# Fetching six of 767 gathered edge tiles row by row from the sync engine instead of with GpSimd's indirect DMAs

### What is the reference?

```python
h = relu(layernorm(x))                                   # [6250, 256]
xf = layernorm(h @ ntm_w.T + ntm_b, norm_g, norm_b)      # [6250, 128], per node
cat = concatenate((xf[src], xf[dst], rbf @ rtm_w.T + rtm_b))
z = layernorm(cat @ l1_w.T + l1_b, ln_g, ln_b)           # [106250, 128], per edge
m = gelu(z) @ l2_w.T + l2_b
x + segment_sum(m, dst) @ mtn_w.T
```

### What does the change do?

Six tiles of edges lose their indirect DMA: the last tile of groups 37, 53, 69, 85 and 101 (128 edges each), and tile 6 of group 103, which holds the last ten edges. SyncE fetches their P rows one by one, each with a DMA of 512 bytes whose address it reads into a register. It does sixteen rows in every pair from pair 10 on, behind that pair's edge loads and ahead of its x unit; the ten rows come in pair 50. The rows land in the part of `x_v` that held the x rows of the first virtual group (16), which is free by then; their indices are loaded there too, in pair 10, by six DMAs of one index per edge. VectorE adds such a tile to `pre_ps` in an instruction of its own (128x128), after one of 128x384 (or of 128x256 in group 103) for the rest of the half group. The semaphore counts that the gathers reach are lowered to match.

```diff
@@ -87,6 +87,15 @@
           for k in range(len(VIRTUAL)) for work, i, p, place in PART_PLACES}
 RELU_PAIRS = {CADENCE * k + p: 4 * k + p for k in range(len(VIRTUAL)) for p in range(4)}
 STAT_TILES = 3
+
+
+ROWS_A_PAIR, ROWS_FROM = 16, 10
+ROW_TILES = [(2 * p + 1, GT - 1) for p in range(ROWS_FROM + P // ROWS_A_PAIR, PAIRS - 1, P // ROWS_A_PAIR)]
+ROW_TILES.append(((REAL_TILES - 1) // GT, (REAL_TILES - 1) % GT))
+LEFT_OVER = EDGES - (REAL_TILES - 1) * P
+ROW_COUNTS = [P] * (len(ROW_TILES) - 1) + [LEFT_OVER]
+assert LEFT_OVER <= ROWS_A_PAIR and ROWS_FROM > VIRTUAL[0] // 2 and len(ROW_TILES) <= GT
+assert not {g for g, _ in ROW_TILES} & set(VIRTUAL) and all(t >= HALF for _, t in ROW_TILES)
 assert NODES + WIN <= TABLE_ROWS and WINDOWS * WIN <= TABLE_ROWS
 
 RSQRT_MAGIC = 0x5F3759DF
@@ -173,6 +182,7 @@
         ssum = sb("ssum", [P, 2, 3 * GT])
         nt = sb("nt", [P, 3, 3 * GT])
         gel = sb("gel", [P, 2, GT, FEAT])
+        row_s, row_i = x_v[:, 0:GT, 0:FEAT], x_v[0:1, 0:GT, FEAT:2 * FEAT].bitcast(I32)
         acc_u = x_v[:, 0, 0:2 * UNIT].rearrange("p (s n) -> p s n", s=2)
         x_u = sb("x_u", [UNIT, 4, HID])
         out_u = sb("out_u", [UNIT, 4, HID])
@@ -279,6 +289,8 @@
         all_src_in = sem("all_src_in")
         v_src_in = sem("v_src_in")
         x_v_in = [sem(f"x_v_in{k}") for k in range(len(VIRTUAL))]
+        row_i_in = sem("row_i_in")
+        row_in = [sem(f"row_in{j}") for j in range(len(ROW_TILES))]
         v_stat = sem("v_stat")
         v_var = sem("v_var")
         v_norm = sem("v_norm")
@@ -393,11 +405,12 @@
             for u in range(UNITS - 2, UNITS):
                 unit(u, u % 2)
 
-        def gathered_by(g, results):
+        def gathered_by(g, a, results):
 
             if not results:
                 return HALF * slot_loaded(g // 2, g // 2 % 2)
-            return 16 * HALF * sum(n not in VIRTUAL for n in range(g % 4, g + 1, 4))
+            by_row = sum(n % 4 == g % 4 and n <= g for n, t in ROW_TILES) if a == 1 else 0
+            return 16 * (HALF * sum(n not in VIRTUAL for n in range(g % 4, g + 1, 4)) - by_row)
 
         def parts_done(p, place):
 
@@ -423,6 +436,33 @@
             sp.dma_start(src_s[:, par, :], src[bass.ds(p, 1), :, :].rearrange("a p t -> (a p) t"))\
               .then_inc(src_in[par], 16)
 
+        def row_sources(sp, j):
+
+            g, t = ROW_TILES[j]
+            with nc.allow_non_contiguous_dma(reason="one index per edge"):
+                sp.dma_start(row_i[:, j, 0:ROW_COUNTS[j]],
+                             src[g // 2:g // 2 + 1, 0:ROW_COUNTS[j], g % 2 * GT + t:g % 2 * GT + t + 1]
+                             .rearrange("a p t -> (a t) p")).then_inc(row_i_in, 16)
+
+        def rows(sp, p):
+
+            n = ROWS_A_PAIR * (p - ROWS_FROM)
+            j, first = divmod(n, P)
+            if n < 0 or j >= len(ROW_TILES) or first >= ROW_COUNTS[j]:
+                return
+            if n == 0:
+                sp.wait_ge(sum_ready, 2 * VIRTUAL[0] + 2)
+                for tile in range(len(ROW_TILES)):
+                    row_sources(sp, tile)
+                sp.wait_ge(row_i_in, 16 * len(ROW_TILES))
+            for row in range(first, min(first + ROWS_A_PAIR, ROW_COUNTS[j]), ROWS_A_PAIR // 2):
+                last = min(row + ROWS_A_PAIR // 2, ROW_COUNTS[j])
+                _, starts = nc.values_load_multi_w_load_instructions(
+                    row_i[:, j, row:last], engines=[mybir.EngineType.SP], min_val=0, max_val=NODES - 1)
+                for k, start in enumerate(starts):
+                    sp.dma_start(row_s[row + k:row + k + 1, j, :], p_table[bass.ds(start, 1), :])\
+                      .then_inc(row_in[j], 16)
+
         def pass_sync(sp, results=False):
 
             def loads(g, h, warm):
@@ -445,6 +485,8 @@
                             for a in range(2):
                                 sp.wait_ge(gathered[1 - par][h][a], HALF * slot_loaded(p - 1, 1 - par))
                     sources(sp, p + 1, 1 - par)
+                if results:
+                    rows(sp, p)
                 if results and later(p, UNIT_LAG):
                     load_x_unit(sp, p - UNIT_LAG, 1 - par, 0)
                 if results and later(p, UNIT_LAG + 2):
@@ -475,7 +517,7 @@
 
                     pool.sem_inc(gather_turn, 1)
                     for t in range(GT):
-                        if last and g * GT + t >= REAL_TILES:
+                        if last and g * GT + t >= REAL_TILES or results and (g, t) in ROW_TILES:
                             continue
                         pool.indirect_dma_start(
                             out=gath[:, par, h, t, :], out_offset=None, in_=p_table,
@@ -545,12 +587,21 @@
                 for a in range(2):
                     t = slice(a * HALF, (a + 1) * HALF)
                     unread = EDGE_TILES - REAL_TILES if isinstance(p, int) and (p, h, a) == (PAIRS - 1, 1, 1) else 0
+                    by_row = [i for n, i in ROW_TILES if results and a == 1 and n == g]
+                    if by_row:
+                        t = slice(a * HALF, by_row[0])
                     dve.wait_ge(gathered[par][h][a],
-                                (gathered_by(g, True) if results else HALF * slot_loaded(p, par)) - 16 * unread)
-                    nc.vector.tensor_tensor(
+                                (gathered_by(g, a, True) if results else HALF * slot_loaded(p, par)) - 16 * unread)
+                    ins = nc.vector.tensor_tensor(
                         z[:, par, h, t, :],
                         pre_ps[:, h, :].rearrange("p (t f) -> p t f", t=GT)[:, t, :],
-                        gath[:, par, h, t, :], ALU.add).then_inc(sum_ready, 1)
+                        gath[:, par, h, t, :], ALU.add)
+                    for i in by_row:
+                        j = ROW_TILES.index((g, i))
+                        dve.wait_ge(row_in[j], 16 * ROW_COUNTS[j])
+                        ins = nc.vector.tensor_tensor(
+                            z[:, par, h, i, :], pre_ps[:, h, i * FEAT:(i + 1) * FEAT], row_s[:, j, :], ALU.add)
+                    ins.then_inc(sum_ready, 1)
 
             def root_step(done, n, first, count, out_of):
 
@@ -1045,7 +1096,7 @@
                     for a in range(2):
 
                         unread = EDGE_TILES - REAL_TILES if par == h == a == 1 else 0
-                        pool.wait_ge(gathered[par][h][a], gathered_by(GROUPS - 4 + 2 * par + h, True) - 16 * unread)
+                        pool.wait_ge(gathered[par][h][a], gathered_by(GROUPS - 4 + 2 * par + h, a, True) - 16 * unread)
                         pool.dma_reset(range(gathered[par][h][a].num, gathered[par][h][a].num + 1))
                         pool.sem_clear(gathered[par][h][a])
             pool.sem_inc(gathers_reset, 1)
```

### What does the profiler show before the change?

One profiled execution on the slowest core, in us unless ns is written; L12 is line 12 of the kernel. 1 busy time (PEld: TensorE's weight loads), 2 busy tenths in 40 slices (PEclk: granted clock), 3 DMA queues, 4 the chain that ended last, 5 costly groups with the idle time before them and its releaser, 6 DMA issues.

```text
span 1077.4 us, 21423 instructions
## 1 busy us (share of the span) xinstructions
PE 865.7 (80%) x5667; PEld 794.1 (74%) x5667; DVE 894.3 (83%) x3360; ACT 651.2 (60%) x2573; POOL 789.0 (73%) x845
## 2 busy tenths in 40 slices
PE   4896798868888878888898888788888788777774
PEld 2675797767777778887787778688888677767663
DVE  5778688888988997998898899799889789868873
ACT  3884576556675667666667566666666646454441
POOL 7776777777777777777777777777777777777760
PEclk9998668787986896788778688878778866866765
DMA  9867323323333333333333333333333333332320
GB/s 233 260 193 209 85 79 86 83 83 84 89 84 86 88 89 85 87 88 87 86 88 87 83 90 90 84 84 89 90 85 89 86 86 88 87 86 80 83 73 21
DMA packets 85545, 105.36 MB, mean 98 GB/s; under 512 B 27044, under 2 KB 67640, under 8 KB 85416
## 3 DMA queue, kind: packets, MB, share of 16 engines
q0 software_dynamic: 27616, 58.71, 21.1%
q1 hardware_dynamic: 56696, 45.01, 14.2%
q10 hardware_dynamic: 1104, 0.18, 0.1%
HBM read 90.95 MB, written 12.88 MB: 96 GB/s over the span
## 4 chain that ended last, share of the span: by engine, by line
POOL 56%; issue 20%; DVE 11%; DMA 2%; PE 1%; ACT 1%; DVEq 1%; POOLq 0%; ACTq 0%
POOL gath L480 56%; DVE z L615 3%; DVE z L601 2%; DMA gath<-p_table,src_all 1%; PE agg_ps L918 1%; DVE z L550 1%; DVE nt L572 1%; DVE onehot L497 1%; DVE nt L570 1%; DVE nt L568 1%; ACT gel L768 0%; DVEq L504 0%; DVE nt L565 0%; DVE diag L521 0%; DMA p_table<-gel 0%
## 5 line engine op out<-in xcount | busy, mean ns | idle before, releaser
L480 POOL DMA_INDIRECT gath<-p_table,src_all x767 | 724.1, 944 | 236.7 <-issue 231.4
L918 PE MATMUL agg_ps<-onehot,gel 128*128 128x80 f32 x1664 | 258.5, 313 | 92.6 <-ACT gel L786 87.7
L918 PEld LDWEIGHTS agg_ps<-onehot,gel 128*128 128x128 f32 x1664 | 239.2, 223 | 119.1 <-issue 71.0
L768 ACT ACTIVATE gel<-z 128x128 f32<-128x128 f32 x832 | 244.8, 299 | 68.5 <-DVE z L550 53.7
L786 ACT ACTIVATE gel<-z 128x512 f32<-128x512 f32 x208 | 129.2, 628 | 239.2 <-DVE z L601 237.2
L911 PE MATMUL pre_ps<-win_q,edge_t 128*128 128x128 f32 x1664 | 254.1, 320 | 15.1 <-ACT edge_t L753 7.3
L911 PEld LDWEIGHTS pre_ps<-win_q,edge_t 128*128 128x128 f32 x1664 | 245.5, 235 | 18.7 <-ACT edge_t L753 9.8
L615 DVE SCALAR_TENSOR_TENSOR z<-z,nt,agg_ps 128x128 f32<-128x128 f32 x832 | 255.0, 341 | 2.1 <-issue 0.2
L550 DVE TENSOR_TENSOR z<-pre_ps,gath 128x512 f32<-128x512 f32 x192 | 125.3, 683 | 96.4 <-DMA gath<-p_table,src_all 86.9
L768 ACT ACTIVATION_READ_ACCUMULATOR gel<-z 128x1 f32 x832 | 158.7, 191 | 0.0
L601 DVE TENSOR_TENSOR z<-z,agg_ps 128x512 f32<-128x512 f32 x208 | 142.8, 687 | 3.7
(11 more groups left out here) (126 smaller groups left out, 942.5 us busy)
## 6 DMA issues: line engine op xcount, KB each, us to landing
edge_t<-in_rbf_t SPq DMA_DIRECT2D x104, 128.0 KB, 2.3
gath<-p_table,src_all POOLq DMA_INDIRECT x767
x_u<-in_x SPq DMA_DIRECT2D x51, 121.0 KB
out<-out_u SPq DMA_DIRECT2D x51, 121.0 KB
x_s<-in_x SPq DMA_DIRECT2D x12, 512.0 KB, 6.5
win_q<-q_table SPq DMA_DIRECT2D x104, 40.0 KB
p_table<-gel SPq DMA_DIRECT2D x12, 256.0 KB, 3.9
q_table<-x_s SPq DMA_DIRECT2D x12, 256.0 KB, 3.3
```

Source lines behind the costliest of these rows:

```text
L480: pool.indirect_dma_start(out=gath[:, par, h, t, :], out_offset=None, in_=p_table, in_offset=bass.IndirectOffsetOnAxis(ap=(src_all[:, g * ...
L768: ins = nc.scalar.activation(gel[:, h, t, :], z[:, par, h, t, :], ACT.Square, accum_out=ssum[:, par, 2 * h * GT + t:2 * h * GT + t + 1])
L918: return nc.tensor.matmul(win_ps[:, h, 0:WIN], gel[:, h, t, :], onehot[:, slot, t, :], start=start, stop=(t == GT - 1), skip_group_check=True)
```

### How fast was the old version?

| what | value |
|---|---|
| median of 3 runs | 1077.47 us (1077.31 to 1078.95) |
| the profiled execution's own time / its span | 1079.2 us / 1077.4 us |
| busy: PE, DVE, ACT, POOL | 865.7, 894.3, 651.2, 789.0 us |
| POOL's indirect DMAs into `gath` (line 480) | 767, of 944 ns; 724.1 us busy |
| POOL's idle time before them | 236.7 us, of it 231.4 "issue" |
| DVE's wait for `gath` before line 550 | 86.9 us in 39 waits |
| SP's wait for TensorE before line 433 | 509.7 us in 99 waits |
| SP's wait for DVE before line 340 | 208.3 us in 48 waits |
| granted TensorE clock, mean | 0.787 of full speed |

### Did it help?

New time over old: 0.9948, so faster.

The kernel with the change took 1072.51 us (median of 5, 1071.86 to 1072.80) against 1077.61 us before (median of 5, 1077.31 to 1079.33): a ratio of 0.9948, with an interval of 0.9937 to 0.9959, or 5.1 us less.

The account below looks back on a forecast made before the run. GpSimd's gather stream, 1.249 us a step, was taken to pace the edge stage. From 1077.61 us, four counting tiles take off 5.0 us and late VectorE instructions add some tenths: 1072.7 us, between 1069.6 and 1075.8.

Parts of the forecast that it names:

- some tenths for the two extra VectorE instructions at the end: In the two late groups, 101 and 103, one more short VectorE instruction each, costing some tenths of a microsecond together.
- only four of six tiles count: GpSimd's gather stream: tiles of groups 37, 53, 69, 85 save 5.0 us; those of 101 and 103 nearly nothing.
- the row work is free: SyncE has room for sixteen rows, estimated at 8 to 11 us; rows are complete a pair or more before VectorE asks.
- The room: SyncE's free time in a pair: 11.7 us from 581.4 us to the next pair's first load.
- The way to the other side: At 1.5 us a row on SyncE, sixteen take 24 us, edge loads fall behind TensorE, about 1200 us; slower 0.10.

Follow-up runs that it names:

- the first four experiments: Only the last two tiles by rows; rows one pair earlier; rows brought with gathers kept; gathers left out without rows: 1079.79, 1072.24, 1078.44, 1073.82 us.

### Why was the prediction right?

**The cause.** The kernel with the change took 1072.51 us against 1077.61 us, because the chain that sets the end holds four steps of GpSimd's gather stream fewer: 731 in place of 735, of 1.249 us each, 5.0 us. GpSimd issues its gathers back to back, 944 ns and a gap of 0.30 us each, from the first to the last, and VectorE waits for it (86.9 us before, 88.2 us after); its busy time a gather is the same with and without the change. The prediction was 1072.7 us, by this sum and some tenths for the two extra VectorE instructions at the end. Between the two traces, from the first gather to the end, the kernel is 4.9 us shorter: the stream gives 5.4 us (918.0 to 912.6, the four steps and 0.4 us from a step that was 0.0005 us shorter), the landing of its last gather on the chain takes 0.7 us longer, and the rest is 0.3 us shorter. That these small terms cancel, so that the total meets the sum to a few tenths, is luck; the count of steps is not.

**That only four of six tiles count held.** The prediction read from the chain of waits that GpSimd's last gather on it was that of 1006.17 us, the last of group 99, with 31 gathers behind it that end nothing. With only the two tiles of groups 101 and 103 brought by rows, the stream ended 2.8 us sooner and the kernel took 1079.79 us against 1078.92 (ratio 1.0006, 0.9998 to 1.0015): no gain. With the five whole tiles moved one pair ahead, so that a fifth counted, the trace lost a fifth step (730), and the kernel took 1072.24 us: 6.2 us, five steps, less than a kernel that brings all rows and keeps all gathers (1078.44 us), which had the same step. Against the kernel before, its ratio does not tell five steps from four. The stretch from the landing of that gather to the end was 68.3 to 68.7 us in six traces of six kernels, whatever came by rows: it runs through VectorE, ScalarE and TensorE, and in the trace of the change its sums come behind the landing of their gathers. The tenths for the two late instructions cannot be seen in it (68.7 us before, 68.4 us with the change).

**That the row work is free held, though it was sized too low.** The prediction put sixteen rows at 8 to 11 us of SyncE; they take 12.4 us, since eight addresses need about 3 us to come into registers and eight DMAs another 3.2 us, 0.40 us each. The estimate had counted mostly the 0.50 us between two loads. The room was mis-sized as well: the prediction read 11.7 us at one place, where 12.4 us by itself would not have fitted. Over the edge stage it was larger: between 300 and 980 us SyncE had waited 518.5 us (374.4 and 144.1), which at some 18 us a pair is 14 us a pair. With the change 37.0 us of these waits were left, and TensorE waited for none of SyncE's loads between 300 and 1000 us. With all rows brought and all gathers kept, the kernel took 1078.44 us against 1078.92 (ratio 0.9985 to 1.0002); with the gathers left out and no rows brought, it took 1073.82 us, the very ratio of the change, 0.9948. Between these two kernels the stretch from the first gather to the end differs by 990.0 - 985.0 = 5.0 us, four steps; had all six tiles counted and the row work cost 2.5 us, it would differ by about 10 us. So neither SyncE's DMAs nor the six extra VectorE instructions of 0.28 us take back anything that these runs can show.

**The way to the other side was real, and nearer than it looked.** The prediction named SyncE falling behind, at 1.5 us a row. It takes about half of that, 12.4 / 16 = 0.78 us; but with eight more row DMAs a pair the kernel took 1121.2 us in one run, beside 1077.42 us for the kernel before, with 52% of its chain on SyncE, and TensorE waited 179.9 us for loads of the Q rows between 300 and 1000 us. With sixteen, SyncE had 37.0 us of waits left over the 680 us from 300 to 980, which at some 18 us a pair is 1 us a pair.

The Trainium skill, Perfetto Trace Analysis, section DMA Optimizations, says that balancing DMAs over the engines that can issue them may help where an engine is busy generating descriptors and the DMA engines are not. The traces agree: DMA was busy for 0.32 of the time in the edge stage before, GpSimd's gather issue was the pace, and moving six issues gave the four steps that lay on the path. Trainium Kernel Development and Optimization, also of the Trainium skill, section Key Constraints, says that issuing from several engines saves the sequencer's issue time only. That too is what was saved here, 1.249 us a tile that counts.

**What stays open.** The first gather started at 85.8 to 88.8 us in the seven traces, behind the landing of the last P rows, and the step was 1.2485 to 1.2505 us in the six whose stream GpSimd paced. Neither was pursued. In the four traces whose kernels bring rows from pair 9 or 10 on, the first gather started at 85.8 to 86.4 us; in the three others at 88.2 to 88.8 us. The gain is not this difference, which the 4.9 us, counted from the first gather on, leave out. Nor does the kernel before always start late: a span of 1075.5 us in an execution that was not traced leaves, by the same sum (less 918.0, 2.6 and 68.7), an estimated start of 86.2 us. But a later start may be in some of its medians: on the chip of the first four experiments it took 1076.96 to 1080.50 us, while the kernel with all rows and all gathers took 1078.13 to 1079.10 us. From this spread, an estimate is that whole times there compare to about 1 us; the count of steps in the traces does not depend on it.

### What carries over to other kernels?

When one engine's instruction stream paces a kernel without a gap, an item taken out of it was worth one step of that stream here, but only up to the last item on the chain of waits; so find that item, and take it or what lies ahead of it. An idle engine can carry the removed work at a much worse price (a row at a time cost SyncE 12.4 us for sixteen rows, where GpSimd gathers 128 in 1.249 us) and the kernel still gains, as long as its own loads come in time, as they did here. Count the address reads as well as the DMAs before filling such an engine: here about 1 us of 18 was left, and eight row DMAs a pair more cost 49 us over the change (1121.2 against 1072.51 us, beside which the kernel before took 1077.42 and 1077.61 us).

### What did the runs show of the hardware?

Reading eight row addresses from SBUF into registers of SyncE (an instruction of 0.73 us in the median, and then 147 ns of register work and an 18 ns check for each) took about as long as issuing eight DMAs with them, 3 us against 3.2. These row DMAs, whose addresses come from registers, are listed at 228 ns each and were issued every 0.40 us.
